# Layer 2's gather: even groups' codes spread by TensorE, odd groups' codes by broadcast loads, one-hots in four buffers

**Profile.** The page is one execution under the profiler, slowest core; times in us unless marked ns, Lnnn a source line. Parts: engine busy times, 40 slices in busy tenths (PEclk is TensorE's granted clock), DMA queues, the critical chain, the costliest instruction groups (busy, mean ns, idle before and its releaser), DMA issues. The chain is left out here.

```text
span 15029.7 us, 342826 instructions
## 1 busy us (share of the span) xinstructions
PE 9816.7 (65%) x102876; PEld 7494.9 (50%) x102877; DVE 10076.5 (67%) x25598; ACT 6461.3 (43%) x12931; POOL 9137.3 (61%) x9803
## 2 busy tenths in 40 slices
PE   3988889999933444444444445568857566667777
PEld 3766666666621222222222245556646455566667
DVE  4222224444435888888888867767756799999996
ACT  0555554444411111111111168736668644456664
POOL 2777777777746777777777766625510044456664
PEclk9999999999965555555555566679965555599998
DMA  3444444444424333333333356524466588733332
GB/s 99 161 151 153 153 151 147 151 153 152 151 61 114 134 137 136 133 133 138 137 133 133 114 170 179 166 85 159 159 162 191 161 269 266 262 93 96 95 96 64
DMA packets 929546, 2177.77 MB, mean 145 GB/s; under 512 B 277078, under 2 KB 294454, under 8 KB 911823
## 3 DMA queue, kind: packets, MB, share of 16 engines
q1 hardware_dynamic: 494774, 1079.91, 24.1%
q0 software_dynamic: 313120, 595.86, 12.7%
q10 hardware_dynamic: 121592, 501.29, 8.7%
HBM read 1075.42 MB, written 1100.91 MB: 145 GB/s over the span
## 5 line engine op out<-in xcount | busy, mean ns | idle before, releaser
L654 POOL DMA_INDIRECT g0ring<-rows_dram,g0idx x3125 | 2985.5, 955 | 1232.4 <-issue 934.4
L1351 POOL DMA_INDIRECT records_dram<-e1rec,e1slot x3125 | 3044.0, 974 | 995.4 <-issue 932.0
L908 DVE SCALAR_TENSOR_TENSOR g0state<-g0state,g0flag,g0ring 128x48 f32<-128x48 f32 x3125 | 839.3, 269 | 1952.1 <-DMA g0ring<-rows_dram,g0idx 1870.8
L1306 PE MATMUL e1gp<-e1w,e1hidden 97*128 97x96 f32 x3126 | 785.8, 433 | 1807.1 <-DVEq L1411 1592.3
L1306 PEld LDWEIGHTS e1gp<-e1w,e1hidden 97*128 97x128 f32 x3126 | 695.5, 327 | 2437.1 <-issue 1956.8
L2176 PE MATMUL t3ps<-t3ring,t3hot 128*128 128x144 bf16 x17792 | 1209.9, 227 | 535.8 <-DVE t3hot L2190 535.8
L2190 DVE TENSOR_SCALAR t3hot<-r_iota,t3small 128x512 bf16<-128x512 bf16 x3892 | 1535.5, 462 | 19.7
L2129 POOL DMA_INDIRECT granules_dram<-g3rows,g3idx x556 | 539.4, 970 | 1627.3 <-DVE g3idx L2098 1601.8
L2244 POOL TENSOR_TENSOR acc<-acc,t3part 128x192 f32 x1668 | 1103.2, 661 | 638.9 <-ACT t3part L2220 432.9
L2176 PEld LDWEIGHTS t3ps<-t3ring,t3hot 128*128 128x128 bf16 x17792 | 1107.3, 98 | 638.3 <-DVE t3hot L2190 638.3
L1332 ACT ACTIVATE e1attrT<-e1tp 80x512 f32<-80x512 f32 x391 | 231.4, 592 | 2546.1 <-PE e1tp L1298 2546.1
(11 more groups left out here) (396 smaller groups left out, 26471.9 us busy)
## 6 DMA issues: line engine op xcount, KB each, us to landing
records_dram<-g0zero ACTq DMA_DIRECT2D x128, 1390.0 KB
s1ring<-records_dram SPq DMA_DIRECT2D x139, 1280.0 KB
granules_dram<-e1zero ACTq DMA_DIRECT2D x128, 1251.0 KB
t2ring<-granules_dram SPq DMA_DIRECT2D x556, 288.0 KB, 3.0
t3ring<-granules_dram SPq DMA_DIRECT2D x556, 288.0 KB, 2.8
g3codes<-dst_codes_dram SPq DMA_DIRECT2D x556, 256.0 KB
spread_dram<-g0zero ACTq DMA_DIRECT2D x130, 1012.5 KB
e1spread<-spread_dram SPq DMA_DIRECT2D x130, 972.0 KB
```

The lines of the kernel that those rows point to most:

```text
L654: gp.indirect_dma_start(ring[:, s, b, :], None, d.rows0, bass.IndirectOffsetOnAxis(ap=idx[:, s, b:b + 1], axis=0)).then_inc(gathered[s], 16)
L908: v.scalar_tensor_tensor(state[:, s, b, :], prev, flag[:, s, b:b + 1], ring[:, s, b, 0:H], ALU.min, ALU.max).then_inc(dv, 1)
L1306: last = pe.matmul(gp_ps[q][:, m * 2 * H:(m + 1) * 2 * H], lhsT=hidden[:, q, m * P:(m + 1) * P], rhs=w2[:, :], start=True, stop=True)
L1351: gp.indirect_dma_start(d.records, bass.IndirectOffsetOnAxis(ap=slot[:, s, b:b + 1], axis=0), rec[:, s, b, :], None).then_inc(scattered[s] ...
```

**Old kernel.**

| what | us |
|---|---|
| median of 3 runs | 15035.98 |
| lowest and highest run | 15028.67, 15038.75 |
| profiled execution, its own time | 15031.34 |
| profiled execution, its span | 15029.7 |
| busy over the span: PE / DVE / ACT / POOL | 9816.7 / 10076.5 / 6461.3 / 9137.3 |
| first and last spreading matmul of `layer2_gather` begin | 9936.9, 10971.4 |
| `layer3_gather`: first and last one-hot begin | 11986.0, 13139.1 |

**Reference program.**

```python
h = jnp.maximum(_layernorm(x, axis=-1), 0.0)

def _L2_gnn_ref(x, edge_index, W, b):
    loops = jnp.arange(N, dtype=edge_index.dtype)
    src = jnp.concatenate([edge_index[0], loops])
    dst = jnp.concatenate([edge_index[1], loops])
    deg = segment_sum(ones, dst)
    dinv = jnp.where(deg > 0, jax.lax.rsqrt(deg), 0.0)
    h = x @ W
    msg = h[src] * (dinv[src] * dinv[dst])[:, None]
    return segment_sum(msg, dst) + b
```

**Modification.** The source codes are now turned and stored to HBM once, ahead of the gather, by `turn_codes`. This is the code that `load_side` had for the destination codes, made a function of its own; the destination codes are turned by a second call behind `load_side`. In `layer2_gather` the groups with an even number keep the spreading matmuls; those with an odd number get their codes, in bf16, by a broadcast load from HBM into one of two buffers in SBUF. The one-hots have four buffers instead of two, and VectorE makes the one-hot of a group two groups ahead of that group's scatter indices.

```diff
+def turn_codes(nc, c, sem, name, codes, dram):
     (the tensor, scalar and store code that load_side had)
...
-        hot, rows, idx = sb("hot", [P, 2, G * P], BF16), ...
+        hot, rows, idx = sb("hot", [P, 4, G * P], BF16), ...
+        loaded = sb("loaded", [P, 2, G * P], BF16)
...
+        @block.sync
+        def _(sp):
+            codes_v = d.src_codes.rearrange("(g b) p -> g (b p)", b=G)
+            with sp.Fori(0, NG // 4) as i:
+                for q in (1, 3):
+                    sp.wait_ge(hot_ready, i * 4 + (q + 1))
+                    sp.dma_start(loaded[:, q // 2, :], codes_v[bass.ds(i * 4 + q, 1), :].to_broadcast([P, G * P])).then_inc(landed[q // 2], 16)
...
                 for k in range(Q):
-                    codes_of(i * Q + (k + 1), (k + 1) % 2)
-                    gather(i * Q + k, k % 2, offs[k])
+                    if k % 2 == 0:
+                        codes_of(i * Q + (k + 2), (k // 2 + 1) % 2)
+                    gather(i * Q + k, k, offs[k])
...
-            def onehot(g, u):
-                v.wait_ge(spread, g + 1)
-                v.wait_ge(made, g * 2 + 2)
-                v.tensor_scalar(hot[:, u, :], codes[:, u, :], r.part1[:, :], None, ALU.is_equal).then_inc(hot_ready, 1)
+            def onehot(i, q):
+                if q % 2:
+                    v.wait_ge(landed[q // 2], i * 16 + 16)
+                else:
+                    v.wait_ge(spread, i * 2 + (q // 2 + 1))
+                v.wait_ge(made, i * 8 + (2 * q + 2))
+                v.tensor_scalar(hot[:, q, :], loaded[:, q // 2, :] if q % 2 else codes[:, q // 2, :], r.part1[:, :], None, ALU.is_equal).then_inc(hot_ready, 1)
...
-                    onehot(i * 4 + q, q % 2)
+                    if not (last and q >= 2):
+                        onehot(i + (q + 2) // 4, (q + 2) % 4)
                     wait_again(v, moved[q], i, 16)
                     v.tensor_scalar(idx[:, q:q + 1], r.didx[:, bass.ds(i * 4 + q, 1)], 0.0, None, ALU.add).then_inc(idx_ready, 1)
...
+        turn_codes(nc, c, sem, "tc_src", r.scode, d.src_codes)
         layer2_gather(nc, c, sem)
         load_side(nc, c, sem)
+        turn_codes(nc, c, sem, "tc_dst", r.dcode, d.dst_codes)
```

More of the change, by code:

```diff
@@ L1737, in spread_code, with _ @@
     return pe.matmul(out, lhsT=code.to_broadcast([P, P]), rhs=ident16[:, :], start=True, stop=True)
+def turn_codes(nc, c, sem, name, codes, dram):
+    r = c.r
+    TILES = -(-NG * G // P)
+    FULL = NG * G // P
+    LAST = NG * G - FULL * P
+    with (
+        nc.sbuf_tensor(name + "_turned", [P, TILES, P], BF16) as turned,
+        nc.psum_tensor(name + "_ps", [P, 2, 4, P], F32) as ps,
+        nc.Block() as block,
+    ):
+        made, kept, stored = (sem(name + "_" + n) for n in ("made", "kept", "stored"))
+        @block.sync
+        def _(sp):
+            sp.wait_ge(kept, -(-TILES // 4))
+            sp.dma_start(dram[0:FULL * P, :].rearrange("(k m) p -> m k p", m=P), turned[:, 0:FULL, :]).then_inc(stored, 16)
+            sp.dma_start(dram[FULL * P:, :], turned[0:LAST, FULL, :]).then_inc(stored, 16)
+            sp.wait_ge(stored, 32)
+        @block.tensor
+        def _(pe):
+            for n in range(-(-TILES // 4)):
+                if n >= 2:
+                    pe.wait_ge(kept, n - 1)
+                for k in range(4 * n, min(4 * n + 4, TILES)):
+                    m = min(P, NG * G - k * P)
+                    last = pe.matmul(ps[0:m, n % 2, k % 4, :], lhsT=codes[:, k * P:k * P + m], rhs=r.ident16[:, :], start=True, stop=True)
+                last.then_inc(made, 1)
+        @block.scalar
+        def _(act):
+            for n in range(-(-TILES // 4)):
+                k = min(4, TILES - 4 * n)
+                act.wait_ge(made, n + 1)
+                if k == 4:
+                    act.activation(turned[:, 4 * n:4 * n + 4, :], ps[:, n % 2, :, :], ACT.Copy).then_inc(kept, 1)
+                else:
+                    full = min(k, FULL - 4 * n)
+                    if full:
+                        act.activation(turned[:, 4 * n:4 * n + full, :], ps[:, n % 2, 0:full, :], ACT.Copy)
+                    act.activation(turned[0:LAST, FULL, :], ps[0:LAST, n % 2, full, :], ACT.Copy).then_inc(kept, 1)
 def layer2_gather(nc, c, sem):
@@ L1747, in layer2_gather @@
         sb = lambda n, s, t=F32: ctx.enter_context(nc.sbuf_tensor("g2" + n, s, t))
-        hot, rows, idx = sb("hot", [P, 2, G * P], BF16), sb("rows", [P, 4, G, GW], BF16), sb("idx", [P, 4], I32)
+        hot, rows, idx = sb("hot", [P, 4, G * P], BF16), sb("rows", [P, 4, G, GW], BF16), sb("idx", [P, 4], I32)
+        loaded = sb("loaded", [P, 2, G * P], BF16)
         codes = ctx.enter_context(nc.psum_tensor("g2codes", [P, 2, 1024], F32))
@@ L1751, in layer2_gather, with _ @@
         (spread, hot_ready, made, kept, idx_ready, go, pe_go) = (sem("g2_" + n) for n in ("spread", "hot_ready", "made", "kept", "idx_ready", "go", "pe_go"))
-        moved = [sem(f"g2_moved{q}") for q in range(4)]
+        moved, landed = [sem(f"g2_moved{q}") for q in range(4)], [sem(f"g2_landed{q}") for q in range(2)]
         block = ctx.enter_context(nc.Block())
+        @block.sync
+        def _(sp):
+            codes_v = d.src_codes.rearrange("(g b) p -> g (b p)", b=G)
[3 more added lines that the diff above has]
+                    sp.dma_start(loaded[:, q // 2, :], codes_v[bass.ds(i * 4 + q, 1), :].to_broadcast([P, G * P])).then_inc(landed[q // 2], 16)
+            for q in range(2):
+                sp.wait_ge(landed[q], 16 * (NG // 4))
         @block.tensor
         def _(pe):
-            pe.sem_inc(hot_ready, 2)
+            pe.sem_inc(hot_ready, 4)
             def codes_of(g, u):
@@ L1765, in gather @@
             def gather(g, u, off):
-                pe.wait_ge(hot_ready, g + 3)
+                pe.wait_ge(hot_ready, g + 5)
                 for h in range(2):
@@ L1777, in _, with turn @@
                 for k in range(Q):
-                    codes_of(i * Q + (k + 1), (k + 1) % 2)
-                    gather(i * Q + k, k % 2, offs[k])
+                    if k % 2 == 0:
+                        codes_of(i * Q + (k + 2), (k // 2 + 1) % 2)
+                    gather(i * Q + k, k, offs[k])
         @block.vector
         def _(v):
-            def onehot(g, u):
-                v.wait_ge(spread, g + 1)
-                v.wait_ge(made, g * 2 + 2)
-                v.tensor_scalar(hot[:, u, :], codes[:, u, :], r.part1[:, :], None, ALU.is_equal).then_inc(hot_ready, 1)
-            v.sem_inc(made, 4)
-            def turn(i):
+            def onehot(i, q):
+                if q % 2:
+                    v.wait_ge(landed[q // 2], i * 16 + 16)
+                else:
+                    v.wait_ge(spread, i * 2 + (q // 2 + 1))
+                v.wait_ge(made, i * 8 + (2 * q + 2))
+                v.tensor_scalar(hot[:, q, :], loaded[:, q // 2, :] if q % 2 else codes[:, q // 2, :], r.part1[:, :], None, ALU.is_equal).then_inc(hot_ready, 1)
+            v.sem_inc(made, 8)
+            def turn(i, last=False):
                 for q in range(4):
-                    onehot(i * 4 + q, q % 2)
+                    if not (last and q >= 2):
+                        onehot(i + (q + 2) // 4, (q + 2) % 4)
                     wait_again(v, moved[q], i, 16)
                     v.tensor_scalar(idx[:, q:q + 1], r.didx[:, bass.ds(i * 4 + q, 1)], 0.0, None, ALU.add).then_inc(idx_ready, 1)
+            onehot(0, 0)
+            onehot(0, 1)
             turn(0)
-            with v.Fori(1, NG // 4) as i:
+            with v.Fori(1, NG // 4 - 1) as i:
                 turn(i)
+            turn(NG // 4 - 1, last=True)
         @block.scalar
@@ L1804, in turn @@
                     for h in range(2):
-                        act.wait_ge(made, i * 8 + (q * 2 + h + 5))
+                        act.wait_ge(made, i * 8 + (q * 2 + h + 9))
                         act.activation(rows[:, q, 4 * h:4 * h + 4, :].rearrange("p (a b) f -> p a (b f)", a=2), got[:, h, :, 0:2 * GW], ACT.Copy).then_inc(kept, 1)
@@ L1827, in load_side @@
     d, r = c.d, c.r
-    TILES = -(-NG * G // P)
-    FULL = NG * G // P
-    LAST = NG * G - FULL * P
     with (
@@ L1834, in load_side @@
         nc.sbuf_tensor("ls_rank", [P, NG // 4, 4], I32) as rank_i,
-        nc.sbuf_tensor("ls_turned", [P, TILES, P], BF16) as turned,
-        nc.psum_tensor("ls_ps", [P, 2, 4, P], F32) as ps,
         nc.Block() as block,
     ):
-        ld, it, dv, codes_ready, made, kept, stored = (sem("ls_" + n) for n in ("loaded", "iota", "dve", "codes_ready", "made", "kept", "stored"))
+        ld, it, dv = (sem("ls_" + n) for n in ("loaded", "iota", "dve"))
         @block.sync
@@ L1844, in _ @@
             sp.wait_ge(ld, 16)
[L1845 to L1872, removed]
         @block.gpsimd
@@ L1886, in _ @@
             step(v.tensor_copy(r.dcode[:, 0:NG * G].rearrange("p (g b) -> p g b", b=G), pair[:, :, :, 1]))
-            v.sem_inc(codes_ready, 1)
             step(v.memset(r.dcode[:, NG * G:], 0.0))
@@ L2334, in gnn @@
```

(1 more changed line is left out.)

**Estimate beforehand.** The prediction took DMA as layer 2's gather's likely new limit, 1.5 us a group for 1.87: 0.37 x 556 = 205 us saved, less 13.9 and about 6 us of turning, net 185 us, giving 14,850 us (14,770 to 14,970).

**Effect.** The edit hardly moved the run time (+0.34%).

The changed kernel takes 15,089.4 us (15,080.3 to 15,093.7) where the kernel before takes 15,036.0 us: a ratio of 1.0034, with a 95% interval of 1.0024 to 1.0043. It is slower, by 53 us; 14,850 us was forecast.

What follows compares the result with a forecast made beforehand.

Steps and rivals of the forecast that it cites:

- way to "slower": Layer 2's gather: TensorE, idle more often, drops to the lower clock, group back at about 1.9 us, about 15,075 us; chance 0.07.
- a loop between TensorE and VectorE: Layer 2's gather, 1.87 us a group: no engine fills it; one-hots wait 276.5 us for codes, spreading 106 us for one-hots.
- 270 us of spreading as a gain: Layer 2's gather: half the spreading matmuls, about 270 of 540.9 us, leave TensorE; its work falls from 1.55 to about 1.06 us a group.
- the DMA as the next limit: Layer 2's gather: scatters plus broadcasts need 1.23 us of DMA a group, 1.5 us at layer 3's 0.81 share.
- the added work: Around layer 2's gather: one more turning of codes, 13.9 us, and about 6 us for destination codes' turning no longer overlapping `load_side`.

**Why the prediction was wrong.**

**The main cause.** Taking the odd groups' spreading matmuls off TensorE shortened no chain, because TensorE meets ScalarE there. The gather's products go to one output buffer in PSUM, the memory that TensorE writes its products to, and TensorE may write each half of the buffer again only when ScalarE has copied it out. Before, eight spreading matmuls stood between two gathers and covered that copy: TensorE waited 8.8 us for ScalarE in the whole stage. Without them it waited 118 us for it, and its granted clock fell. At the full clock nothing of the gain is left: a turn of four groups takes 7.30 us, for 7.26 before with twice the spreads. The low clock then makes the kernel slower, as the next paragraph tells. An odd gather began 1.24 to 1.48 us after the one ahead of it, in place of 1.49 to 1.58. With a second output buffer, paid for with one of the two codes buffers, the stage from first to last gather matmul fell from 1,076 to 959.5 us and the kernel from 15,089 to 14,965 us, under the 15,036 of the kernel before. TensorE's waits for ScalarE hardly fell in sum, 101.5 for 118 us, but 82 us of them then came right after ScalarE had itself waited for a scatter. The Trainium skill says, in Perfetto Trace Analysis, Matmuls, that independent matmul groups should rotate through different PSUM banks so that their evacuation overlaps the next group's matmuls; the 116 us of the stage that two buffers brought agree with it.

**The clock.** The prediction's way to "slower" was that TensorE, idle more often, drops to the lower clock, with matmuls nearly twice as long: about 15,075 us, at a chance of 0.07. By the estimate that follows, this is what made the kernel slower and not merely no faster. The granted clock of the stage fell from 0.95 to 0.73, a mixture of the two levels of 1.2 and 2.4 GHz, and the gather matmul went from 236 to 286 ns in the mean and from 226 to 315 in the median, less than twice. What TensorE did had changed by the missing spreads and by waits of 0.34 to 0.57 us that stood at every second group in their place. With the eight spreads per odd group put back, their products unread, the clock was 0.95 again and the kernel took 15,054 us, 36 us less with 2,224 matmuls more. A turn of the changed kernel took 7.30 us at the full clock, 7.94 at the low one and 7.76 on average; from these, and from a turn of 7.48 us at the full clock with four unread spreads per odd group, the low clock is estimated to cost 39 to 64 us of a stage that grew by 43. With two output buffers it costs nothing that shows: a group took 1.74 us at a clock of 1.00 and 1.72 at 0.78. So the branch named what made the kernel slower and left out what took the gain away. That it came near in time (15,075 for 15,089) is in part luck, since too high a price of the matmuls stood in for the handoff. The Trainium skill has a like pattern in TensorE: Matmul & The Clock Gate, "A second HAM failure mode: psum-queue depth-cycling": short idles between groups of matmuls, as the PSUM buffers are cycled, make the clock change between its levels. The clock of 0.73 here agrees, and so does 0.95 with the gaps filled.

**Step that failed: "a loop between TensorE and VectorE".** The prediction read the 276.5 us that one-hots waited for codes and the 106 us that codes waited for one-hots as a loop that making one-hots earlier would open. One-hots did come two groups ahead, and the odd ones fell from 1,284 to 478 ns. With TensorE's old stream of matmuls under them the stage still took 1,041.7 us, for 1,032.7 before. That points to TensorE's own stream, with 0.8 to 1 us of waiting at each turn of the loop, as what set the pace; in the changed kernel TensorE waited under 7 us for one-hots, and VectorE 570 us for codes.

**Step that failed: 270 us of spreading as a gain.** The 2,224 matmuls left, as counted. In place of the 1.55 us a group of TensorE work that were to fall to 1.06, it came to 809 / 556 = 1.45 us: each matmul was longer at the lower clock. And TensorE's idle time grew, from 184 to 275 us, with the new wait, so that a group took 1,076 / 556 = 1.94 us instead of 1.5. The sum took engines one by one and left out the edge between two of them that had cost nothing until then: the output buffer.

**Step that did not come to the test: the DMA as the next limit.** The estimate of 1.5 us a group by the DMA share was never reached; the share was 0.66, and ScalarE and VectorE waited 17 us in all for scatters to land. With the broadcasts left out after the first two odd groups the kernel took 15,083 us, the same, at a DMA share of 0.39. As a limit behind the handoff it shows: with two output buffers those waits come to 453 us and a group takes 1.73 us, not 1.5. How much of this is the DMA's was not separated. The change also put each scatter's indices behind a later group's one-hot in VectorE's queue: in the changed kernel GpSimd waited 444 us for indices, 195 of them before the first scatter, where it was 0.8 us before. That cost nothing there, but it makes scatters go out later.

**Right: the added work.** Turning the source codes ahead of the gather and the destination codes behind `load_side` was put at 20 us; the trace shows 13.5 and 3.4.

**What stays open.** The share of the clock is an estimate from few turns; a wait filled with matmuls is shorter and its clock higher at once, so no run moved the clock alone. Whether the waits or the smaller number of matmuls brought the clock down was not separated either: with two output buffers, and no more matmuls than the changed kernel, it was 0.83. The wait of about a microsecond at each loop turn, in which the engine's idle time has no releaser in the trace, was not tried.

**What to carry to other kernels.**

Before work is taken off an engine, look at what this work lies on top of: find the wait that would end last if it were gone, buffers that a third engine empties among them, and price the step between two pieces of work by that wait and not by the work removed. Here the output buffer had to be doubled for the lighter stream to be worth anything. Where TensorE gets gaps, read the granted clock beside the busy time, since a busy share that hardly falls with a quarter fewer matmuls means that each of them became longer.

**What the runs showed of the hardware.**

Unread matmuls made the kernel faster: 2,224 more of them in the places of a wait, 15,054 us for 15,089, with the granted clock from 0.73 to 0.95. With waits of 0.34 to 0.57 us at every second group the stage's granted clock was 0.73, and with about half of the time waited filled it was 0.84.

The one-hot comparison of 128 x 1,024 elements took 1,284 ns from float32 codes in PSUM and 478 ns from bf16 codes in SBUF, median, with GpSimd issuing scatters beside it.

A broadcast of 256 KB for every second group raised the DMA share from 0.39 to 0.67 without any time lost that could be measured, while the scatters had slack.
